# The last addition and layer norm inside the last FFN's parts, and 20 more tokens for the even cores

### Which function is being tuned?

```python
def reference(...):                       # x: (4, 4096, 1024) float32
    x = L0_attn_x
    # causal attention, 16 heads, then a layer norm
    x = _layernorm(x + _L0_attn_ref(x, W_q, W_k, W_v, W_o))
    # two local layers, then the last addition and layer norm
    x = _layernorm(x + _L0_ffn_ref(x, ...))
    return x

def _layer(x, ...):                       # one of the DEPTH = 2 local layers
    ...                                   # window attention of 512, x = x + o @ wo
    h = shift_token(x)
    h = layernorm(h) * lg + lb
    a, g = split(h @ w1 + b1)             # 1024 -> 2 x 2730
    return x + (a * gelu(g)) @ w2 + b2    # 2730 -> 1024
```

### What does the change do?

`stage_final` goes away. In the last layer's FFN (`FIN`), pass q = 1 adds `x0spill` to `X`, loaded in pieces of one feature chunk into four slots that share memory with the first buffer of squares. In the last pass (`LASTQ`) the statistics, variance, centering and normalization of tile t-2 stand between the pieces of tile t, and those of the last two tiles stand around and after the last output products. The output products of that pass use two PSUM banks in place of four, as banks 6 and 7 hold the statistics. The bf16 copy that the statistics read moves from VectorE to ScalarE. `SPLIT` goes from 2528 to 2548: even cores own 2548 tokens (tiles of 509 or 510), odd cores 1548 (tiles of 387).

```diff
@@ -13,7 +13,7 @@
 
 D = 1024
 NTOK = 4096
-SPLIT = 2528
+SPLIT = 2548
 NEG = -1.0e9
 IDK = 64
 INNER = 512
@@ -1517,6 +1517,20 @@
     h2d = B.sem(f"f{l}_h2")
     o_done = B.sem(f"f{l}_o")
     rsd = B.sem(f"f{l}_resid")
+    LASTQ = NPT - 1
+    FIN = l == 1
+    Y0 = R.base[1]
+    if FIN:
...
 
     PASS = [0]
     for (q, t) in ITEMS:
@@ -1528,7 +1542,12 @@
         gl = [sb(f"gl{i}", [128, RW], BF16) for i in range(2)]
         mcs = [sb(f"mc{i}", [128, RW], F32) for i in range(2)]
         rss = [sb(f"rs{i}", [128, RW], F32) for i in range(2)]
-        sq = [sb(f"sq{i}", [128, 8, RW], BF16) for i in range(2)]
+        x0 = sb("x0_sq0", [128, 4, RW], F32)
+        sq = [x0[:].bitcast(BF16).rearrange("p a (b t) -> p (a b) t", b=2),
+              sb("sq1", [128, 8, RW], BF16)]
+        if FIN:
+            x03 = B.x0s.rearrange("(c p) t -> p c t", p=128)
+            y3 = B.y.rearrange("(c p) t -> p c t", p=128)
         X, XB = B.X, B.XB
         W = [B.WA, WB]
 
@@ -1549,9 +1568,28 @@
             return (4, 5) if t == 1 else (6, 7)
 
         def out_bank(i, c):
-            return 4 + c % 2 if i < NT else 4 + c % 4
+            return 4 + c % 2 if i < NT or (FIN and i >= LASTQ * NT) else 4 + c % 4
 
         with nc.Block() as block:
+            @block.sync
+            def _(sp):
+                if not FIN:
+                    return
+                for t, (r0, w) in enumerate(OWN_T):
+                    for c in range(8):
+                        j = 8 * t + c
+                        if j == 0:
+                            sp.wait_ge(st, NT)
+                        elif j >= 4:
+                            sp.wait_ge(x0a, j - 3)
+                        sp.dma_start(out=x0[:, j % 4, 0:w], in_=x03[:, c, r0:r0 + w]).then_inc(x0_ld[j % 4], 16)
+                for t, (r0, w) in enumerate(OWN_T):
+                    for h in range(2):
+                        sp.wait_ge(fdone, 8 * t + 4 * h + 4)
+                        sp.dma_start(out=y3[:, 4 * h:4 * h + 4, r0 - Y0:r0 - Y0 + w],
+                                     in_=X[:, 4 * h:4 * h + 4, r0:r0 + w]).then_inc(y_st, 16)
+                sp.wait_ge(y_st, 32 * NT)
+
             @block.gpsimd
             def _(g):
                 w13 = G[f"w1_{l}"].rearrange("(d p) c -> p d c", p=128)
@@ -1601,6 +1639,21 @@
                                        start=(c == 0), stop=(c == 7))
                     mm.then_inc(st, 1)
 
+                def last_stats(t):
+                    r0, w = OWN_T[t]
+                    if t == 0:
+                        pe.wait_ge(rsd, 8 * NT * LASTQ)
+                    else:
+                        pe.wait_ge(fvar, t)
+                    for c in range(8):
+                        pe.wait_ge(fsq, 8 * t + c + 1)
+                        pe.matmul(B.bank(6)[:, 0:w], B.onesD[:], XB[:, c, hcols(c, r0, w)],
+                                  start=(c == 0), stop=(c == 7))
+                    for c in range(8):
+                        mm = pe.matmul(B.bank(7)[:, 0:w], B.onesD[:], sq[t % 2][:, c, 0:w],
+                                       start=(c == 0), stop=(c == 7))
+                    mm.then_inc(fst, 1)
+
                 stats(0)
                 stats(1)
                 n = 0
@@ -1614,7 +1667,7 @@
                         pe.wait_ge(h2d, PASS[i + 1])
                     if no == 0:
                         pe.wait_ge(var, 2)
-                    elif i < NT and no >= 2:
+                    elif (i < NT or (FIN and i >= LASTQ * NT)) and no >= 2:
                         pe.wait_ge(rsd, no - 1)
                     elif i >= NT:
                         pe.wait_ge(rsd, max(no - 3, min(no, 8 * NT)))
@@ -1651,11 +1704,17 @@
                                 out(i - 1, oc)
                                 oc += 1
                                 no += 1
+                        if FIN and q == LASTQ and k == 0 and t >= 2:
+                            last_stats(t - 2)
                     if q == 0 and t + 2 < NT:
                         stats(t + 2)
+                if FIN:
+                    last_stats(NT - 2)
                 for c in range(8):
                     out(len(ITEMS) - 1, c)
                     no += 1
+                if FIN:
+                    last_stats(NT - 1)
 
             @block.scalar
             def _(a):
@@ -1680,6 +1739,25 @@
                     a.wait_ge(nrm, 8 * t + c + 1)
                     a.activation(out=xs, in_=xs, func=AF.Identity, scale=B.pcol(l, PV_G, c),
                                  bias=B.pcol(l, PV_B, c)).then_inc(h_rdy, 1)
+
+                def last_square(t, c):
+                    r0, w = OWN_T[t]
+                    if t == 0 and c == 0:
+                        a.wait_ge(x0a, 8 * NT)
+                    if t >= 2 and c == 0:
+                        a.wait_ge(fst, t - 1)
+                    a.wait_ge(rsd, 8 * (LASTQ * NT + t) + c + 1)
+                    a.copy(out=XB[:, c, hcols(c, r0, w)], in_=X[:, c, r0:r0 + w])
+                    a.activation(out=sq[t % 2][:, c, 0:w], in_=X[:, c, r0:r0 + w],
+                                 func=AF.Square).then_inc(fsq, 1)
+
+                def last_rstd(t):
+                    r0, w = OWN_T[t]
+                    s = rss[t % 2][:, 0:w]
+                    a.wait_ge(fvar, t + 1)
+                    a.activation(out=s, in_=s, func=AF.Ln, bias=B.epsln[:]).then_inc(flnl, 1)
+                    a.wait_ge(flnl, t + 1)
+                    a.activation(out=s, in_=s, func=AF.Exp, scale=-0.5).then_inc(frst, 1)
 
                 for c in range(8):
                     square(0, c)
@@ -1707,9 +1785,20 @@
                         if q == 0 and k < 3 and t + 2 < NT:
                             for c in ((0, 1), (2, 3, 4), (5, 6, 7))[k]:
                                 square(t + 2, c)
+                        if FIN and q == LASTQ:
+                            if k == 1 and t >= 2:
+                                last_rstd(t - 2)
+                            if t >= 1:
+                                for c in range(2 * k, 2 * k + 2):
+                                    last_square(t - 1, c)
                     if q == 0 and t + 1 < NT:
                         for c in range(4, 8):
                             scale(t + 1, c)
+                if FIN:
+                    last_rstd(NT - 2)
+                    for c in range(8):
+                        last_square(NT - 1, c)
+                    last_rstd(NT - 1)
 
             @block.vector
             def _(v):
@@ -1739,6 +1828,39 @@
                     v.wait_ge(chain, 10 * t + 3 + c)
                     v.tensor_mul(out=xs, in0=xs, in1=rss[t % 2][:, 0:w]).then_inc(nrm, 1)
 
+                def last_variance(t):
+                    r0, w = OWN_T[t]
+                    m = mcs[t % 2][:, 0:w]
+                    s = rss[t % 2][:, 0:w]
+                    v.wait_ge(fst, t + 1)
+                    if t >= 2:
+                        v.wait_ge(fdone, 8 * (t - 1))
+                    v.tensor_copy(out=m, in_=B.bank(6)[:, 0:w]).then_inc(fchain, 1)
+                    v.wait_ge(fchain, 10 * t + 1)
+                    v.tensor_mul(out=s, in0=m, in1=m).then_inc(fchain, 1)
+                    v.wait_ge(fchain, 10 * t + 2)
+                    v.tensor_sub(out=s, in0=B.bank(7)[:, 0:w], in1=s).then_inc(fvar, 1)
+
+                def last_center(t, c):
+                    r0, w = OWN_T[t]
+                    xs = X[:, c, r0:r0 + w]
+                    v.tensor_sub(out=xs, in0=xs, in1=mcs[t % 2][:, 0:w]).then_inc(fchain, 1)
+
+                def last_norm(t, c):
+                    r0, w = OWN_T[t]
+                    xs = X[:, c, r0:r0 + w]
+                    v.wait_ge(frst, t + 1)
+                    v.wait_ge(fchain, 10 * t + 3 + c)
+                    v.tensor_mul(out=xs, in0=xs, in1=rss[t % 2][:, 0:w]).then_inc(fdone, 1)
+
+                def add_x0(t, c):
+                    r0, w = OWN_T[t]
+                    j = 8 * t + c
+                    xs = X[:, c, r0:r0 + w]
+                    v.wait_ge(x0_ld[j % 4], 16 * (j // 4 + 1))
+                    v.wait_ge(rsd, j + 1)
+                    v.tensor_add(out=xs, in0=xs, in1=x0[:, j % 4, 0:w]).then_inc(x0a, 1)
+
                 variance(0)
                 for c in range(8):
                     center(0, c)
@@ -1754,6 +1876,8 @@
                     v.wait_ge(o_done, no + 1)
                     if q > 0:
                         v.wait_ge(rsd, no - 8 * NT + 1)
+                    if FIN and q == 1:
+                        v.wait_ge(x0a, 8 * t + c + 1)
                     if q == 0:
                         v.scalar_tensor_tensor(out=xs, in0=B.bank(out_bank(i, c))[:, 0:w],
                                                scalar=B.pcol(l, PV_B2, c), in1=xs, op0=ALU.add,
@@ -1799,133 +1923,36 @@
                                 resid(i - 1, oc)
                                 oc += 1
                                 no += 1
+                        if FIN and q == 1:
```

(39 more changed lines are left out.)

### Where does the old version spend its time?

One profiled execution on the slowest core, in us unless ns is written; L12 is line 12 of the kernel. 1 busy time (PEld: TensorE's weight loads), 2 busy tenths in 40 slices (PEclk: granted clock), 3 DMA queues, 4 the chain that ended last, 5 costly groups with the idle time before them and its releaser, 6 DMA issues. The chain is left out here.

```text
span 3109.7 us, 46803 instructions; the slowest of 8 cores (3035.9 to 3109.7 us)
## 1 busy us (share of the span) xinstructions
PE 2658.4 (85%) x14658; PEld 1195.1 (38%) x14658; DVE 1326.4 (43%) x2365; ACT 1573.5 (51%) x2170; POOL 281.0 (9%) x446
## 2 busy tenths in 40 slices
PE   5989999999999999724577769999998786899993
PEld 2433333333333333200333334555544344455551
DVE  1224333323322222216655657444446655634438
ACT  0177678877799979614255556111111555611112
POOL 2000100010000000002100030001100000201100
PEclk9999999999999999955888879999999888899995
DMA  7143534143242140164200022222221000523204
GB/s 113 28 71 53 106 51 92 32 88 71 34 92 39 28 96 9 30 150 154 75 6 6 8 35 49 31 31 42 34 42 26 11 5 3 82 31 60 46 1 166
DMA packets 119252, 165.16 MB, mean 53 GB/s; under 512 B 10926, under 2 KB 84720, under 8 KB 118884
## 3 DMA queue, kind: packets, MB, share of 16 engines
q0 software_dynamic: 67904, 93.11, 20.1%
q1 hardware_dynamic: 51108, 68.97, 7.1%
HBM read 229.39 MB, written 28.49 MB: 83 GB/s over the span
## 5 line engine op out<-in xcount | busy, mean ns | idle before, releaser
L812 ACT ACTIVATE LA_ex<-psAll 128x768 bf16<-128x768 f32 (+3 forms) x1128 | 935.5, 858 | 198.5 <-PE psAll L728 123.3
L1701 ACT ACTIVATE LF_gl<-psAll,pvc 128x416 bf16<-128x416 f32 (+2 forms) x198 | 118.5, 598 | 634.9 <-PE psAll L1643 634.7
L728 PE MATMUL psAll<-LA_Q,LA_K 64*128 64x384 bf16 (+3 forms) x2256 | 393.9, 345 | 17.0 <-ACT LA_ex L812 9.7
L747 PE MATMUL psAll<-LA_ex,LA_V 128*65 128x384 bf16 (+3 forms) x1128 | 388.1, 344 | 0.1
L751 PE MATMUL psAll<-LA_ex,LA_V 128*128 128x384 bf16 (+3 forms) x1128 | 382.0, 339 | 0.2
L1790 DVE SCALAR_TENSOR_TENSOR LF_h<-psAll,pvc,LF_gl 128x416 bf16<-128x416 f32 (+2 forms) x198 | 126.6, 640 | 443.9 <-ACT LF_gl L1701 427.9
L728 PEld LDWEIGHTS psAll<-LA_Q,LA_K 64*128 64x128 bf16 x2256 | 110.3, 93 | 401.8 <-issue 397.9
L1382 ACT ACTIVATE LL_ex<-psAll,bias_l 128x768 bf16<-128x768 f32 (+8 forms) x220 | 172.6, 807 | 123.8 <-PE psAll L1320 118.1
L842 DVE RECIPROCAL LA_rd<-LA_rd 128x384 f32<-128x384 f32 (+2 forms) x48 | 137.0, 2855 | 203.2 <-DMA LA_rd<-denspill 203.1
L1284 PE MATMUL psAll<-LXB,LWA 128*128 128x384 bf16 (+3 forms) x832 | 153.1, 350 | 51.3 <-PEq L921 18.8
L1762 DVE TENSOR_TENSOR LX<-LX,psAll 128x416 f32<-128x416 f32 (+2 forms) x360 | 189.2, 568 | 3.6 <-PE psAll L1622 3.4
(11 more groups left out here) (170 smaller groups left out, 3222.7 us busy)
## 6 DMA issues: line engine op xcount, KB each, us to landing
LWA<-w POOLq DMA_DIRECT2D x54, 256.0 KB, 7.9
LA_W<-wqc POOLq DMA_DIRECT2D x48, 256.0 KB, 4.0
LA_W<-woc POOLq DMA_DIRECT2D x48, 256.0 KB, 4.5
LA_W<-wkc POOLq DMA_DIRECT2D x40, 256.0 KB, 4.5
LF_WB<-w POOLq DMA_DIRECT2D x36, 256.0 KB, 14.8
LL_r<-rspill SPq DMA_DIRECT2D x16, 416.0 KB, 4.7
x0spill<-LX SPq DMA_DIRECT2D x4, 1664.0 KB, 10.3
LZ_x<-x0spill SPq DMA_DIRECT2D x4, 1568.0 KB, 7.6
```

Of the source, the lines that this page charges most:

```text
L728: mm = pe.matmul(B.bank(2 * (n % 2) + side)[:, lo:w], K[64 * side:64 * side + 64, hp, kb * 128:(kb + 1) * 128], Q[64 * side:64 * side + 64 ...
L747: pe.matmul(AV[0][0:65, lo:w], V4[:, kb, hp, 0:65], ex[n % NEX][:, 0, lo:w], start=(kb == 0), stop=last)
L812: a.activation(out=ex[n % NEX][:, :, lo:w], in_=B.ps[:, 2 * (n % 2):2 * (n % 2) + 2, lo:w], func=AF.Exp, scale=0.125).then_inc(exp_d, 1)
```

### How long did it take before?

| | |
|---|---|
| time, median of 3 runs | 3114.09 us (3113.04 to 3346.99) |
| time of the profiled execution | 3111.27 us |
| span of its slowest core (core 1) | 3109.7 us |
| spans of the even cores 0, 2, 4, 6 | 3043.9, 3035.9, 3043.6, 3043.1 us |
| spans of the odd cores 1, 3, 5, 7 | 3109.7, 3100.4, 3108.0, 3097.5 us |
| PE busy, core 1 | 2658.4 us (85%) |
| ACT busy, core 1 | 1573.5 us (51%) |
| DVE busy, core 1 | 1326.4 us (43%) |

### What was expected?

Odd cores were taken to set the time, with TensorE the limit in the last FFN pass and VectorE in the final stage: 3114 - 37 (fusion) - 16 (tokens) = 3061 us, range 3043 to 3084.

### What happened to the run time?

Change in run time: -1.4%.

The changed kernel took 3068.57, 3069.09 and 3069.64 us, the kernel before 3113.04 and 3114.09; here and below only executions in which neither die held a lower clock than the other are compared. The ratio is 0.9857, 95% interval 0.9829 to 0.9886: about 44.5 us less, where 53 were forecast. It is faster, by less than 2%. The odd cores still set the time, with 3051.7 to 3067.0 us in the profiled execution; the even ones came to 3007.2 to 3012.4.

A forecast was written before the change was run, and what follows sets the result against it.

The forecast's parts named there:

- within 2%: Whole kernel: a time within 2% of the kernel before, chance 0.69; faster by over 2% had 0.29, slower 0.02.
- the fusion of the last addition and layer norm into the FFN: Odd cores' end: about 74 us of final stage leave the path, 37 come back, so 37 us are saved.
- What stands behind the last addition: Odd cores' end: normalization 3.9, variance 1.7, rstd with centering 4, normalization 3.9 and store 4.3 us, together 18 us.
- The length of TensorE's waits: Last FFN pass: stalls of 3.5 us in each of two tiles, 7 us, and 4 us ahead of the last outputs.
- 8 for the statistics: Last FFN pass: sixteen statistics matmuls cost 2.7 us; three tiles inside the pass make 8 us.
- the far case: FFN: late x0 loads in pass 1, and late gelus dropping TensorE's clock in the last pass; about 60 us back, 3120 us.
- The tokens: Odd cores, twenty tokens less: about 9 us in two FFNs and 7 us in attention and local layers, 16 us.
- The x0 loads in pass 1: FFN pass q = 1: adding x0 fits in VectorE's idle time; the opposing case had its loads wait behind weight loads.

### Why was the prediction off by eight microseconds?

The forecast was 3061 us and 53 us saved; about 3069 us and 44.5 saved were measured. That lies in the range of 3043 to 3084, and within 2% was the likeliest case, but the fusion of the last addition and layer norm into the FFN was forecast at 37 us and gave 27.

Two terms are used below. The last stretch of an odd core runs from the start of the last product in pass 4 that reads the weights `WA` to the core's end; as the mean of the four odd cores it can be compared between kernels to one or two microseconds. An output product is a matmul of the FFN's second layer; it writes a PSUM bank, which VectorE must add into `X` before the bank is free again.

**The main cause of the outcome.** The last addition and layer norm were a stage of their own of 74 us, in which VectorE worked and TensorE hardly did; 74.3 us stood behind the last output product on core 7 before, 18.8 after. Moving its work into the FFN took that stage off the path and lengthened the FFN's end by 27.5 us, from 79.1 to 106.6. The fusion alone, with the old split, took 27.4 us off the kernel (ratio 0.9912), and the 20 tokens alone about 14 (3100.3 and 3107.2 against 3117.8 us). Those two make 41 of the 44.5.

**What stands behind the last addition: right.** A normalization, a variance, root and centering, a normalization and the store were put at 18 us; from the end of the last addition (3048.98) to the end of core 7 (3067.0) it took 18.0.

**The length of TensorE's waits: right.** They were put at 7 us in two tiles, for a gelu held up by the root's two table loads and its wait for the variance, and 4 us ahead of the last outputs, for variance and centerings. TensorE waited 3.2 + 2.9 and 4.8 us for VectorE's additions, 11.0 in all. Moving the root one chunk later on ScalarE removed the first two and took 7.5 us off the last stretch. The Trainium skill, page "ScalarE: Activation LUTs", section "What ACT_TABLE_LOAD costs", puts a table load at about 1283 ns, and a drain that comes with every switch at another 1380. The trace agrees with the first, 1.28 us, and does not show the second: on core 7 the gelu at 2997.97 us started 1.30 us after the load ahead of it.

**The step that failed: a wait was charged with its own length only.** The sum gave 37 us back: 8 for the statistics, 11 for waits, 18 behind. Measured are 27.5 inside the FFN, 28.5 with 1 us for the shorter tiles (estimated from 387 against 392 tokens over 79 us), plus 18.8. The missing part is 28.5 - 8 - 11 = 9.5 us. Of it 8.5 us is time in which TensorE was busy at a lowered clock behind each wait. On core 7 the 24 last output matmuls took 9.16 us, where the same 24 took 5.41 at a clock of 1.00 in the kernel with the centerings moved (3.75 us lost); the 16 statistics matmuls took 5.06 us in place of 2.66, less a wait of 0.24 (2.2); eight a-products took 2.77 us in place of 1.48 (1.3); eight outputs took 2.75 in place of 1.80 (0.95), and the first eight outputs and eight g-products behind the first wait lost 0.35 together. The granted clock had a mean of 0.65, 0.56 and 0.50 in the stretches behind the three waits and was 1.00 ahead of them. That wait is another 0.24 us, and some 0.5 us can be estimated for the overlap: a matmul of 0.33 us starts 0.16 us before the end of the one ahead of it, and behind a wait it does not. The last 0.3 us stays open. In place of zero the term for the clock should have been 8.5 us. The prediction did name the falling clock, but as the far case that would cost 60 us together with late x0 loads, with nothing of it in the sum.

Two runs show, at the last of the three waits, that the clock is what costs. With the centerings moved behind the last additions the wait was 1.04 us, the clock stayed at 1.00 and the same 24 matmuls took 5.41 us. Starting from the kernel with the later root, with 22 idle matmuls in the wait of 4.8 us, and nothing else changed, they took 5.7 us in place of 9.1 at 1.00 in place of 0.50, and the last stretch was 3.5 us shorter. For the first two waits the share of the clock is read from the granted clock and not tried by itself. The Trainium skill, page "TensorE: Matmul & The Clock Gate", section "What's actually happening", has a gate that halves TensorE's clock once it has been idle and gives it back once it is busy again. By that rule a wait can cost more than itself, and the trace agrees: the granted clock was 1.00 ahead of the waits and 0.50 behind the longest, but 1.00 too behind the wait of 1.04 us.

**The tokens: about right, but loosely measured.** Twenty tokens less on the odd cores were put at 16 us. They gave 14.0 alone by the slowest core, in the mean of two executions, 9.0 by the mean of the odd cores, and 17 as the rest of 44.5 less 27.4; the runs do not settle it closer than that. The even cores rose by 24 us with the tokens alone (3046.0 to 3069.8 in the mean), where some 20 was forecast, which cost nothing as the odd cores set the time.

**The x0 loads in pass 1: right.** The first layer norm's result `x0` is added in pass 1 of the FFN, and the far case had its loads come late. On core 7 VectorE waited 2.6 us for them and TensorE not at all; they landed in 2.6 us in the median.

### What carries over to other kernels?

When a serial tail is moved into a stage that TensorE bounds, price every new wait of TensorE twice: its length, and what the matmuls behind it take at half clock until it recovers. Here three waits of 2.9 to 4.8 us, 11.0 in all, cost 8.5 us more in slow matmuls; a wait of 1.04 us cost no more than itself. Work that another engine must do before it frees a PSUM bank is better put behind the freeing, even if all of it comes back at the end: moving 3.9 us of centering from ahead of the last outputs to behind them took 4.0 us off the last stretch. And a computation with a table load of its own should stand on ScalarE where its input is already there: one chunk later took 7.5 us off the last stretch.

### What did the hardware show unexpectedly?

Matmuls whose results nobody uses made the last stretch shorter: 22 of them, 3.79 us of work in a wait of 4.8 us, took 3.5 us off it, as the granted clock stayed at 1.00.

Equal cores reach the same instruction at times that lie further apart than what a move inside a stage saves: the start of the last stretch of the odd cores of the changed kernel lay between 2926.3 and 2941.6 us in one execution, while the stretch itself took 124.3 to 125.4. What sets that earlier difference was not tried. A stage's own length, taken from one core's trace between two of its own instructions, repeated on the four odd cores within 0.2 to 2.0 us in every kernel but one (3.0 us with the tokens alone), where the whole-kernel comparison has an interval of 9 us on either side. It does not show in a single whole-kernel time: with the centerings moved the stretch was 4.0 us shorter and the kernel, at 3073.84 us, some 5 us longer.
